# Two of sixteen states multiplied by a diagonal on TensorE, and the chain from xn to Softplus at other slots

## The edit

For states 2 and 3 ScalarE no longer scales 512 columns of delta x; it scales the 128 columns of the identity, which gives a diagonal matrix of B, and TensorE multiplies delta x (as the weights) by this diagonal, where it transposed before. The preparation of the next chunk has new slots on PE, ACT and DVE. The last chunk is stored in four parts, each as soon as it is taken, where one store followed all four.

```diff
@@ -23,6 +23,7 @@
 NBP = 2
 NA = 3
 NB = 3
+BY_DIAGONAL = (2, 3)
 NM = 2
 EPS = 1e-5
 FP8_MAX = 448.0
@@ -47,21 +48,21 @@
 STORE_AT = 4
 
 
-PE_AT = {"xnT0": 0, "xnT1": 2, "xnT2": 4, "xnT3": 6, "dbl": 8, "pre0": 17, "pre1": 18, "pre2": 22, "pre3": 23,
-         "BT": 25, "turn0": 30, "turn1": 33, "turn2": 36, "turn3": 39}
-PROJECT_AT = [8, 10, 12, 14]
-D_AT = [38, 44, 49, 57]
-FFN_AT = [20, 26, 34, 35, 41, 42, 46, 47]
-
-ACT_AT = {"xnT0": 2, "xnT1": 4, "xnT2": 6, "xnT3": 8, "dbl": 16,
-          "soft0": 22, "soft1": 23, "soft2": 26, "soft3": 27,
-          "BT": 30, "norm0": 46, "norm1": 49, "norm2": 52, "norm3": 55}
-
-TWO_DECAYS = range(16, 22)
-NO_DECAY = range(22, 28)
-
-DVE_AT = {"power0": 3, "power1": 5, "power2": 7, "power3": 8, "step": 16,
-          "turn0": 33, "turn1": 36, "turn2": 39, "turn3": 42}
+PE_AT = {"xnT0": 0, "xnT1": 1, "xnT2": 5, "xnT3": 6, "dbl": 10, "pre0": 19, "pre1": 20, "pre2": 26, "pre3": 27,
+         "BT": 30, "turn0": 33, "turn1": 36, "turn2": 39, "turn3": 42}
+PROJECT_AT = [10, 12, 14, 16]
+D_AT = [41, 47, 50, 57]
+FFN_AT = [22, 24, 29, 31, 35, 38, 44, 45]
+
+ACT_AT = {"xnT0": 3, "xnT1": 4, "xnT2": 8, "xnT3": 9, "dbl": 19,
+          "soft0": 24, "soft1": 25, "soft2": 29, "soft3": 30,
+          "BT": 34, "norm0": 49, "norm1": 52, "norm2": 55, "norm3": 58}
+
+TWO_DECAYS = range(17, 24)
+NO_DECAY = range(24, 31)
+
+DVE_AT = {"power0": 2, "power1": 3, "power2": 7, "power3": 8, "step": 18,
+          "turn0": 36, "turn1": 39, "turn2": 42, "turn3": 45}
 
 TAKE_AT = [9, 10, 11, 12]
 
@@ -323,6 +324,7 @@
         D_added = sem("D_added")
         diagD_ready = sem("diagD_ready")
         stored = sem("stored")
+        last_stored = [sem(f"last_stored{i}") for i in range(NC)]
 
         block = ctx.enter_context(nc.Block())
 
@@ -411,9 +413,12 @@
                         load_crep(step)
 
             for_chunks(sp, body)
-            sp.wait_ge(y_taken, chunks * NC)
-            sp.dma_start(out_dram[chunks - 1], xt[:, (chunks - 1) % NX]).then_inc(stored, 16)
-            sp.wait_ge(stored, 16 * chunks)
+            for i in range(NC):
+                sp.wait_ge(y_taken, (chunks - 1) * NC + i + 1)
+                sp.dma_start(out_dram[chunks - 1][:, i], xt[:, (chunks - 1) % NX, i]).then_inc(last_stored[i], 16)
+            sp.wait_ge(stored, 16 * (chunks - 1))
+            for i in range(NC):
+                sp.wait_ge(last_stored[i], 16)
 
         @block.gpsimd
         def _(pool):
@@ -529,7 +534,10 @@
                         act.wait_ge(BT_scaled, 1)
                 if n == 0:
                     act.wait_ge(duT_ready, NC * Q + i + 1)
-                ins = a.activation(bT[:, s % NB, i], duT[:, q, i], ACT.Copy, scale=BT[:, q, i, n:n + 1])
+                if n in BY_DIAGONAL:
+                    ins = a.activation(bT[:, s % NB, i, 0:P], ident[:, :], ACT.Copy, scale=BT[:, q, i, n:n + 1])
+                else:
+                    ins = a.activation(bT[:, s % NB, i], duT[:, q, i], ACT.Copy, scale=BT[:, q, i, n:n + 1])
                 if i == NC - 1:
                     ins.then_inc(bT_ready, 1)
 
@@ -757,7 +765,7 @@
             def times_x(kind, K, Q, q, i):
 
                 bank = take(kind, K, f"turn{i}")
-                wait(dve, bT_ready, (Q - 1) * NS)
+                wait(dve, b_ready, (Q - 1) * NS * NC)
                 v.tensor_tensor(duT[:, q, i], bank[:, :], xn[:, i], ALU.mult).then_inc(duT_ready, 1)
 
             def power(kind, K, Q, q, i):
@@ -1079,8 +1087,13 @@
                             pe.wait_ge(bT_ready, K * NS + n + 1)
                         wait(pe, scan_done, unit - NBP + 1)
                         for j in range(NC):
-                            last = t.transpose(BP[unit % NBP][:, j * P:(j + 1) * P],
-                                               bT[:, buffer, j, c * P:(c + 1) * P], ident[:, :])
+                            if n in BY_DIAGONAL:
+                                last = t.matmul(BP[unit % NBP][:, j * P:(j + 1) * P],
+                                                duT[:, q, j, c * P:(c + 1) * P], bT[:, buffer, j, 0:P],
+                                                start=True, stop=True)
+                            else:
+                                last = t.transpose(BP[unit % NBP][:, j * P:(j + 1) * P],
+                                                   bT[:, buffer, j, c * P:(c + 1) * P], ident[:, :])
                         last.then_inc(b_ready, 1)
                         slot = n * NC + c
                         if n >= LAG:
```

## What the kernel has to compute

```python
xn = _layernorm(x, axis=-1)
x_dbl = xn @ W_x.T
delta_r, Bm, Cm = jnp.split(x_dbl, [64, 80], axis=-1)
delta = softplus(delta_r @ W_dt.T + b_dt)
A = -jnp.exp(log_A)
A_bar = jnp.exp(delta[..., None] * A)
b_el = delta[..., None] * Bm[:, :, None, :] * xn[..., None]
# h[l] = A_bar[l] * h[l-1] + b_el[l], per channel and state, along the sequence
y = jnp.einsum('bldn,bln->bld', h, Cm)
out = x + (y + xn * D_param) + (fp8(xn) @ fp8(weight).T + bias)   # fp8: scaled by the largest |value| of the tensor
```

## Where the time went without the edit

| | |
|---|---|
| time before, median of 3 | 996.47 us (996.1 to 999.46) |
| the profiled execution | 1001.03 us |
| its span on the slowest core | 999.2 us |
| spans of the eight cores | 988.1 to 999.2 us |
| busy: PE, DVE, ACT, POOL | 858.7, 894.3, 909.7, 699.1 us |
| mean granted TensorE clock, cores 0 to 3 and 4 to 7 | 0.932 and 0.959 |

### Its profile

One profiled execution on the slowest core, in us unless ns is written; L12 is line 12 of the kernel. 1 busy time (PEld: TensorE's weight loads), 2 busy tenths in 40 slices (PEclk: granted clock), 3 DMA queues, 4 the chain that ended last, 5 costly groups with the idle time before them and its releaser, 6 DMA issues.

```text
span 999.2 us, 17366 instructions; the slowest of 8 cores (988.1 to 999.2 us)
## 1 busy us (share of the span) xinstructions
PE 858.7 (86%) x6236; PEld 727.6 (73%) x6236; DVE 894.3 (89%) x893; ACT 909.7 (91%) x1720; POOL 699.1 (70%) x428
## 2 busy tenths in 40 slices
PE   4778988881589988998998899889999999997997
PEld 3767777771468766876787688778968887886786
DVE  3999999998879989999798899988998899898996
ACT  2989899999699989999999899999989988999992
POOL 0003000000599998999799899989998997999996
PEclk8989999995699999999899999999888888999999
DMA  9997899980013112212312432243134123223422
GB/s 251 321 329 269 281 323 346 343 303 20 18 36 93 44 46 91 91 48 90 87 43 43 95 87 53 44 89 89 45 55 129 44 43 77 53 43 53 96 59 57
DMA packets 40682, 118.13 MB, mean 118 GB/s; under 512 B 5043, under 2 KB 5043, under 8 KB 33430
## 3 DMA queue, kind: packets, MB, share of 16 engines
q1 hardware_dynamic: 40598, 117.04, 41.0%
HBM read 108.37 MB, written 8.65 MB: 117 GB/s over the span
## 4 chain that ended last, share of the span: by engine, by line
DVE 31%; PE 26%; ACT 23%; POOL 11%; issue 6%; SPq 1%; DMA 1%; POOLq 0%; DVEq 0%; ACTq 0%
DVE bT L824 11%; PE BP L1082 10%; ACT avals L538 10%; ACT bT L532 9%; POOL h L464 9%; DVE h L878 8%; PE Y L1040 8%; DVE bT L817 2%; DVE bT L819 2%; DVE bT L818 2%; DVE xt L780 2%; PE M L953 1%; PE Y L1059 1%; PE Y L1049 1%; PE M L938 1%
## 5 line engine op out<-in xcount | busy, mean ns | idle before, releaser
L464 POOL TENSOR_TENSOR h<-h,crep 128x1024 f32<-128x1024 f32 x256 | 604.1, 2376 | 28.0 <-DVE h L878 17.3
L532 ACT ACTIVATE bT<-duT,BT 128x512 f32<-128x512 f32 x512 | 363.1, 716 | 4.6 <-PE BP L1082 4.0
L538 ACT ACTIVATE avals<-delta,Aneg 128x512 f32<-128x512 f32 x512 | 360.6, 715 | 0.1
L1082 PE MATMUL BP<-ident,bT 128*128 128x128 f32 x2048 | 335.6, 290 | 27.4 <-DVE h L878 18.6
L878 DVE TENSOR_TENSOR_SCAN h<-avals,state,BP 128x512 f32<-128x512 f32 x256 | 310.3, 1263 | 32.7 <-PE BP L1082 28.3
L878 DVE TENSOR_TENSOR_SCAN h<-avals,BP 128x512 f32<-128x512 f32 x256 | 295.7, 1204 | 41.4 <-PE BP L1082 39.7
L1040 PE MATMUL Y<-ident,h 128*128 128x128 f32 x2048 | 320.5, 282 | 10.4 <-POOL h L464 10.3
L1082 PEld LDWEIGHTS BP<-ident,bT 128*128 128x128 f32 x2048 | 244.7, 147 | 115.6 <-DVE h L878 53.1
L1040 PEld LDWEIGHTS Y<-ident,h 128*128 128x128 f32 x2048 | 250.9, 145 | 13.0 <-POOL h L464 13.0
L462 POOL COPY state<-h 128x2 f32<-128x2 f32 x128 | 24.9, 195 | 185.9 <-DVE h L878 185.6
L1019 PEld LDWEIGHTS BP<-xt 128*128 128x128 f32 x426 | 55.2, 199 | 42.0 <-ACT xt L549 41.3
(11 more groups left out here) (165 smaller groups left out, 904.8 us busy)
## 6 DMA issues: line engine op xcount, KB each, us to landing
crep<-c_rows SPq DMA_DIRECT2D x128, 256.0 KB, 3.9
h<-in_L_attn_u SPq DMA_DIRECT2D x27, 1024.0 KB, 9.3
avals<-in_L_attn_u SPq DMA_DIRECT2D x26, 1024.0 KB, 9.2
duT<-in_L_attn_u SPq DMA_DIRECT2D x9, 1024.0 KB, 9.6
xt<-in_L_attn_u SPq DMA_DIRECT2D x8, 1024.0 KB, 8.3
out<-xt SPq DMA_DIRECT2D x8, 1024.0 KB, 8.1
delta<-in_L_ffn_weight SPq DMA_DIRECT2D x1, 1024.0 KB
c_rows<-dbl SPq DMA_DIRECT2D x8, 32.0 KB, 7.9
```

The costliest lines, as they stand in the source:

```text
L464: g.tensor_tensor(hn, hn, crep[:, step % NCREP].unsqueeze(1).to_broadcast([P, NC // 2, L]), ALU.mult).then_inc(prod_done, 1)
L532: ins = a.activation(bT[:, s % NB, i], duT[:, q, i], ACT.Copy, scale=BT[:, q, i, n:n + 1])
L538: a.activation(avals[:, (K * NS + n) % NA, c], delta[:, q, c], ACT.Exp, scale=Aneg[:, c, n:n + 1]).then_inc(a_ready, 1)
L1082: last = t.transpose(BP[unit % NBP][:, j * P:(j + 1) * P], bT[:, buffer, j, c * P:(c + 1) * P], ident[:, :])
```

## Timing with the edit

Run time went down by 1.3%.

The changed kernel takes 984.5 us (median of four executions, 983.4 to 985.38), the kernel before, beside it, 996.9 us. The ratio is 0.9871, with a 95% interval of 0.985 to 0.9892: 12.4 us less. The eight cores span 975.8 to 983.6 us in the profiled execution. A few executions of these kernels were slower by some per cent, with the cores of one die at a lower granted clock; all medians and ratios here are of the others.

What follows compares the result with a forecast made beforehand. The prediction took no engine alone to bound the loop, with GpSimd taking over as limit. About 12 us from ScalarE, less 6 for TensorE, plus 2 from the store, net about 8, gave 988 us, between 974 and 1003.

Steps and rivals of the forecast that it cites:

- No engine alone bounds the loop, and 56 us is all that GpSimd could give back, about half of it issue gaps and the tail: Chunk loop of 739 us: GpSimd, unchanged, is busy 683 us, so at most 56 us could come back.
- The diagonals save 28 us of ScalarE: Row scalings on ScalarE: 64 shrink from 512 to 128 columns, 714 to about 275 ns each, saving about 28 us.
- Of 28 us on ScalarE about 12 reach the end: End of the kernel: about 12 us of ScalarE's 28 us saving shorten the time, since GpSimd takes over as limit.
- The later slots let ScalarE make more decays before it waits, and that turns its saving into time: Chain from xn to Softplus: later slots allow more decays before the projection wait, turning ScalarE's saving into time; no separate size.
- TensorE gives back about 6 us, mostly in the low-clock chunks: TensorE's real fp32 multiplications in early slots: about 6 us of their extra work lengthens the time, mostly at low clock.
- where I had put 29: TensorE's extra work for 64 fp32 multiplications in place of transposes: 0.45 us each, 29 us, more at low clock.
- the other outcome that I had named: Rival on TensorE: its 29 us lie almost wholly on the path, two BP buffers stopping VectorE; about 1008 us; slower 0.20.
- The divided store returns about 2 us: Last chunk's store: of 4.6 us behind the last addition, splitting the store returns about 2 us.
- The sum was 8 us: Whole kernel: the forecast's net gain from ScalarE, TensorE and the store, about 8 us.

## Afterwards

### Why the prediction was right in its direction and wrong in its reason

The main cause of the 12.4 us is the new order of the preparation of the next chunk. It is not the diagonals. With the new slots and the divided store but without a single diagonal the kernel took 982.2 us, and with the diagonals and the store in the old slots 996.9 us, against 996.9 before and 984.5 after. The slots are worth about 12 to 13 us, the store 1.9 us by the traces, and the diagonals nothing; by the medians they cost about 2 us, within the intervals.

Point by point:

- **No engine alone bounds the loop, and 56 us is all that GpSimd could give back, about half of it issue gaps and the tail: this held in the main.** GpSimd's work stayed (683.2 and 682.5 us in the loop of the slowest core), and its mean wait for scans fell from 34.7 to 25.6 us; 22.9 us without diagonals. With 34.7 us of waits for scans, somewhat under half of the 56 us was issue gaps and the tail.
- **The diagonals save 28 us of ScalarE: too large.** I took the difference of two mean durations, and durations of ScalarE's instructions overlap. The small instructions took 399 ns, and the busy time fell by 22.3 us on the slowest core. Counted by how far they moved ScalarE's end on, the 64 small ones took 18.7 us on the mean of the cores, 0.29 us each. The Trainium skill, page "ScalarE: Activation LUTs", section "What ACT_TABLE_LOAD costs", gives for an instruction with one pointer operand about 280 ns + 0.833 ns a column and an overlap of 93 ns between neighbours; an estimate from it is 613 and 294 ns, 20.4 us for 64 instructions. The trace agrees: in the chain of waits such a 512-column instruction moves the end on by 0.61 us, and the small ones took the 0.29 us just said.
- **Of 28 us on ScalarE about 12 reach the end: this is the step that failed.** None can be seen there. When TensorE only transposed the small diagonal tile, which leaves out the factor delta x and TensorE's extra work but keeps ScalarE's saving, the kernel took 982.5 us, the same as with no saving and no extra work (982.2 us); each scatters over 6 us, so a few us could hide, but not 12. The mean of the cores shows where the saving went. Against the kernel without diagonals `bT` moved ScalarE's end on by 20.3 us less after the change (314.7 to 275.7 + 18.7), and ScalarE waited for TensorE 22.1 us more (17.5 to 39.6); with the tile only transposed it waited 17.7 us more. ScalarE was 91% busy in the profile before, but it was rarely what VectorE waited for there: 2.4 us, against 60.6 us for TensorE. The diagonals are made and used just ahead of `dbl`, and at `dbl` ScalarE waited for TensorE's projection already, 12.2 us on the slowest core.
- **The later slots let ScalarE make more decays before it waits, and that turns its saving into time: half right.** More decays ahead do help: without diagonals, and with `pre` and the transposes of xn moved already, seven double slots in place of six with Softplus a slot later brought VectorE's wait for decays from 10.3 to 3.6 us and the time from 993.1 to 991.4 us, with intervals that overlap. But that needs no saving. What I didn't see is the stop on the other engine: TensorE's projection `pre2` stood in the queue ahead of transposes that were ready, and waited for ScalarE's Softplus. With two BP buffers VectorE stopped 2.81 us behind it. Moving `pre2` and `pre3` two slots later alone took VectorE's wait for TensorE from 60.6 to 40.5 us, and the time to 992.9 us; about half of the freed wait came back at the decays, 2.4 to 12.1 us, until the other slots moved too, and 4.1 us of it in VectorE's instruction on `xq`.
- **TensorE gives back about 6 us, mostly in the low-clock chunks: the size was near for one case, the place was not.** On the mean of the cores the diagonals kept TensorE busy 24.1 us longer (647.5 to 671.6 us), where I had put 29. With ScalarE writing 512 columns again while TensorE multiplied by the diagonals, the kernel took 988.8 us: a price of 6.6 us against the 982.2 us without diagonals. Beside the saving it was about 2 us, and the other outcome that I had named, nearly all of it on the path and about 1008 us, did not come. It was paid with the clock mostly full: the slowest core after the change was granted 1.00 from 580 to 660 and from 740 to 820 us.
- **The divided store returns about 2 us: right.** 4.6 us behind the last addition became 2.7 us.

The sum was 8 us and 12.4 were measured. That it came so near, and in the right direction, was in good part luck: a gain of the slots that I had not priced stood in for a gain of the diagonals that was not there.

The Trainium skill, page "Perfetto Trace Analysis", section "Identifying the Most-Contended Engine", has one optimise the engine with the highest occupancy first. In the loop GpSimd and ScalarE stood highest here, and taking 20 us from ScalarE brought nothing that shows. The same page, section "Optimization Strategy", has one look for the gaps on that engine and for what blocks it. The runs bear this out: GpSimd's gaps in the loop were waits for VectorE's scans (34.7 us on the mean of the cores), and VectorE's were waits for TensorE (60.6 us). These shrank though TensorE had more to do after the change than before (671.6 against 655.0 us).

What stays open: which of the later projection, `dbl`, `turn`, `norm` and `step` bring the about 3 us that no run isolates, how large the parts of the slots are beyond the scatter, and why pairing the transposes of xn alone made the kernel before slower by 3.8 us.

### What to carry to other kernels

In a pipeline of engines that each run a fixed queue, a piece of side work that waits stops everything ready behind it: place it behind the point where what it needs is sure to be there, and look in the waits for who is held up by whom before taking work off the engine that looks fullest. A relieved engine only helps where others wait for it; here 60.6 us of VectorE's idle time were TensorE's and 2.4 us ScalarE's. When a change has several parts, run each alone: the part that looked like the main one earned nothing here, and the table of slots beside it about 12 us.

### What the runs showed of the hardware

One of VectorE's instructions takes between 0.67 and 3.2 us on these cores for the same work, the one that makes the rounding step in `xq` (2048 bf16 columns, once a chunk). Its durations on the slowest core, minimum, median and maximum in ns, before and after the change:

```profile
L775 DVE TENSOR_SCALAR xq<-xq x8: 667/1458/2546, 253.6 to 840.1; 128x2048 bf16<-128x2048 bf16 x8
```

```profile
L783 DVE TENSOR_SCALAR xq<-xq x8: 669/2292/3225, 253.5 to 828.7; 128x2048 bf16<-128x2048 bf16 x8
```

Two lines of the timeline of one core show what it waits for, from the kernel of before with only `pre2`, `pre3` and the transposes of xn at new slots:

```profile
553.27 7.02 POOL L464 TENSOR_TENSOR h<-h,crep 128x1024 f32<-128x1024 f32 x3
...
557.95 2.88 DVE L775 TENSOR_SCALAR xq<-xq 128x2048 bf16<-128x2048 bf16 x1
```

GpSimd's third product ends at 560.29 us, and VectorE's instruction at 560.83, 0.54 us later by these rounded values. In the traces of all runs, 64 of these instructions each, every one that took over 0.72 us ended 0.55 or 0.56 us after an instruction of GpSimd did. So it stands until GpSimd's running instruction is done. The Trainium skill, page "SBUF — State Buffer", section "Who interferes with whom", says that VectorE in a two-port mode and GpSimd take a shared pair of ports for a whole instruction and the second one blocks; the trace agrees. With GpSimd busy for 94 to 95% of the loop it is a matter of phase: per core these eight instructions took 12.1 us before and 15.5 us after the change, so 3.4 us of what VectorE no longer waited went here.

A scan that takes its initial value from a tile took 1263 ns, one that starts from zero 1205 ns. With 64 scans a chunk that is 3.7 us. The second chunk of each sequence starts from the state, and these were the longer ones before and the ones that gained. From one chunk's first scan to the next one's, leaving out the first and the last of the eight chunks, the median over the cores was 93.5 us for them and 88.4 us for the others; with the new slots and no diagonals it was 90.9 and 88.2 us.
